# Attention weights transposed in fp32 and split into bf16 halves behind the transposes, and one weight load moved in the queue

### Which function is being tuned?

```python
h = layernorm(x)
q = h @ Wq.T + bq;  k = h @ Wk.T + bk;  v = h @ Wv.T + bv
scores = q @ k.T / sqrt(1024)
sign_mask = sign(scores) + (scores == 0)
masked = where(causal, scores * sign_mask, -inf)     # |scores|, causal
x = x + softmax(masked) @ v @ Wo.T + bo
h = layernorm(x); hp = h shifted by one token (zeros first)
xr = mu_r * h + (1 - mu_r) * hp;  xk = mu_k * h + (1 - mu_k) * hp
x = x + sigmoid(xr @ Wr.T) * (square(relu(xk @ Wk2.T)) @ Wv2.T)
```

### What does the change do?

The second exponential (bf16, high half) and GpSimd's subtraction (low half) are gone, with the tile `phl` and the semaphore `gp_lo`. TensorE transposes the fp32 exponentials instead of the two bf16 halves. ScalarE then copies the transposed fp32 exponentials from PSUM to bf16 (high half), and VectorE subtracts that from the PSUM tile (low half). VectorE takes the maximum of item i ahead of the eviction of item i-1. GpSimd runs `finish` as soon as a query block is accumulated. The 4 MB load of the first feed-forward weight, issued before the first chunk, is issued behind the loads of the fifth.

```diff
@@ -136,7 +136,6 @@
     o_sb = at("o_sb", 96, [128, 4096])
     a_sb = [at(f"a_sb{i}", 112 + 2 * i, [128, 512]) for i in range(2)]
     p_sb = [at(f"p_sb{i}", 116 + 2 * i, [128, 512]) for i in range(2)]
-    phl = [at(f"phl{i}", 120 + 2 * i, [128, 1024], BF16) for i in range(2)]
     pT = [at(f"pT{i}", 124 + 2 * i, [128, 1024], BF16) for i in range(2)]
     js = at("js", 128, [128, 512])
     xb = [at(f"xb{i}", 130 + 4 * i, [128, 1024]) for i in range(2)]
@@ -192,7 +191,6 @@
     dv_st = sem("dv_st")
     ac_p = sem("ac_p")
     ac_hi = sem("ac_hi")
-    gp_lo = sem("gp_lo")
     pe_t = sem("pe_t")
     dv_pt = sem("dv_pt")
     pe_pv = sem("pe_pv")
@@ -404,9 +402,6 @@
         for n in range(2):
             e.dma_start(out=xb[n].ap(), in_=xr3[epi_blk[n]]
                         ).then_inc(xb_ld[n], 16)
-        for w in range(1):
-            e.dma_start(out=f_w[w].ap(), in_=wcd.ap()[w]
-                        ).then_inc(fw_ld[w], 16)
         for n in range(NCK):
             g, j = chunks[n]
             if n + 2 < NCK:
@@ -421,6 +416,9 @@
             if j == g:
                 store_x1(4 * g + 2)
                 store_x1(4 * g + 3)
+            if n == 4:
+                e.dma_start(out=f_w[0].ap(), in_=wcd.ap()[0]
+                            ).then_inc(fw_ld[0], 16)
             if n == NCK - 4:
                 load_xin(e, 0)
 
@@ -605,20 +603,14 @@
 
         def weights_t(i):
             n = items[i][3]
-            e.wait_ge(ac_hi, i + 1)
+            e.wait_ge(ac_p, i + 1)
             if i >= 2:
                 e.wait_ge(dv_pt, i - 1)
-            o = bank(2 + i % 2).bitcast(BF16)
+            o = bank(2 + i % 2)
             for kb in range(n // 128):
-                e.transpose(o[:, kb * 128:(kb + 1) * 128],
-                            phl[i % 2].ap()[:, kb * 128:(kb + 1) * 128],
-                            c_idb.ap())
-            e.wait_ge(gp_lo, i + 1)
-            for kb in range(n // 128):
-                mm = e.transpose(
-                    o[:, 512 + kb * 128:512 + (kb + 1) * 128],
-                    phl[i % 2].ap()[:, 512 + kb * 128:512 + (kb + 1) * 128],
-                    c_idb.ap())
+                mm = e.transpose(o[:, kb * 128:(kb + 1) * 128],
+                                 p_sb[i % 2].ap()[:, kb * 128:(kb + 1) * 128],
+                                 c_idf.ap())
             mm.then_inc(pe_t, 1)
 
         def values(i):
@@ -966,17 +958,10 @@
 
         def weights_out(i):
             n = items[i][3]
-            e.wait_ge(pe_t, i + 1)
-            if i >= 2:
-                e.wait_ge(pe_pv, i - 1)
-            src = bank(2 + i % 2).bitcast(BF16)
-            if n == 512:
-                e.tensor_copy(pT[i % 2].ap(), src).then_inc(dv_pt, 1)
-            else:
-                e.tensor_copy(
-                    bass.AP(pT[i % 2], 0, [[1024, 128], [512, 2], [1, n]]),
-                    src.rearrange("p (h n) -> p h n", h=2)[:, :, 0:n]
-                ).then_inc(dv_pt, 1)
+            e.wait_ge(ac_hi, i + 1)
+            e.tensor_tensor(pT[i % 2].ap()[:, 512:512 + n],
+                            bank(2 + i % 2)[:, 0:n], pT[i % 2].ap()[:, 0:n],
+                            op=OP.subtract).then_inc(dv_pt, 1)
 
         def maximum(i):
             g, j, s, n = items[i]
@@ -1056,10 +1041,10 @@
 
         e.memset(s_car.ap(), 0.0)
         for i in range(NI + 2):
+            if i < NI:
+                maximum(i)
             if 1 <= i <= NI:
                 weights_out(i - 1)
-            if i < NI:
-                maximum(i)
             if i == NI - 1:
                 mix(0, 0)
             if i >= 2:
@@ -1212,6 +1197,15 @@
         e.wait_ge(st_v[0], 32 * NU)
         e.wait_ge(st_v[1], 32 * NU)
         phase = [0] * 4
+
+        def weights_hi(i):
+            n = items[i][3]
+            e.wait_ge(pe_t, i + 1)
+            if i >= 2:
+                e.wait_ge(pe_pv, i - 1)
+            e.copy(pT[i % 2].ap()[:, 0:n], bank(2 + i % 2)[:, 0:n]
+                   ).then_inc(ac_hi, 1)
+
         for i in range(NI):
             g, j, s, n = items[i]
             q = i % 2
@@ -1220,9 +1214,10 @@
             blk = 4 * g + s
             e.activation(a, bank(i % 2)[:, 0:n], AF.Abs, scale=1.0 / 32,
                          bias=s_r.ap()[:, blk:blk + 1]).then_inc(ac_abs, 1)
+            if i >= 1:
+                weights_hi(i - 1)
             e.wait_ge(dv_st, i + 1)
             if i >= 2:
-                e.wait_ge(gp_lo, i - 1)
                 e.wait_ge(pe_t, i - 1)
             if i >= 4:
                 e.wait_ge(dv_o, i - 3)
@@ -1238,10 +1233,9 @@
             e.activation(p_sb[q].ap()[:, 0:n], a, AF.Exp, bias=new,
                          accum_out=s_lp.ap()[:, i % 4:i % 4 + 1]
                          ).then_inc(ac_p, 1)
-            e.activation(phl[q].ap()[:, 0:n], a, AF.Exp, bias=new
-                         ).then_inc(ac_hi, 1)
             if i == NI - 7:
                 sqrt_ln2(e, 0)
+        weights_hi(NI - 1)
 
 
         def mix_hi(u, c):
@@ -1334,17 +1328,8 @@
             e.wait_ge(dv_x1, t + 1)
             e.tensor_tensor(o, o, c_bp.ap(), op=OP.add).then_inc(gp_x1, 1)
 
-        for i in range(NI):
-            n = items[i][3]
-            q = i % 2
-            e.wait_ge(ac_hi, i + 1)
-            if i >= 2:
-                e.wait_ge(pe_t, i - 1)
-            e.tensor_tensor(phl[q].ap()[:, 512:512 + n], p_sb[q].ap()[:, 0:n],
-                            phl[q].ap()[:, 0:n], op=OP.subtract
-                            ).then_inc(gp_lo, 1)
-            if i - 2 in epi_no:
-                finish(epi_no[i - 2])
+        for t in range(NBLK - 2):
+            finish(t)
 
 
         def mix_lo(u, c):
@@ -1360,9 +1345,9 @@
 
         mix_lo(0, 0)
         mix_lo(0, 1)
-        finish(epi_no[NI - 2])
+        finish(NBLK - 2)
         mix_lo(0, 2)
-        finish(epi_no[NI - 1])
+        finish(NBLK - 1)
         for c in range(3, NCH):
             mix_lo(0, c)
         for u in range(NU):
```

### Where does the old version spend its time?

One profiled execution on the slowest core, in us unless ns is written; L12 is line 12 of the kernel. 1 busy time (PEld: TensorE's weight loads), 2 busy tenths in 40 slices (PEclk: granted clock), 3 DMA queues, 4 the chain that ended last, 5 costly groups with the idle time before them and its releaser, 6 DMA issues.

```text
span 3370.0 us, 44058 instructions; the slowest of 8 cores (3362.7 to 3370.0 us)
## 1 busy us (share of the span) xinstructions
PE 3303.1 (98%) x16345; PEld 1588.1 (47%) x16666; DVE 1169.0 (35%) x1977; ACT 694.8 (21%) x1298; POOL 682.3 (20%) x548
## 2 busy tenths in 40 slices
PE   7999999999889999999999999999999999999999
PEld 3444444444444454454444454444444444444444
DVE  7543333321233333232232232236344244244140
ACT  3211111111112222122222222222221221221220
POOL 3146100000121211121121121113333133143141
PEclk9999999999999999999999999999999999999999
DMA  5257422214663525252252243232311021021011
GB/s 171 88 180 261 144 95 91 89 66 153 204 223 133 200 101 186 92 197 100 100 175 101 101 144 123 90 120 74 133 69 64 12 76 50 26 76 44 32 51 38
DMA packets 73647, 376.89 MB, mean 112 GB/s; under 512 B 7648, under 2 KB 7904, under 8 KB 65376
## 3 DMA queue, kind: packets, MB, share of 16 engines
q1 hardware_dynamic: 66096, 348.88, 29.9%
q0 software_dynamic: 6912, 25.17, 2.3%
q10 hardware_dynamic: 432, 0.01, 0.0%
HBM read 277.57 MB, written 96.47 MB: 111 GB/s over the span
## 4 chain that ended last, share of the span: by engine, by line
PE 95%; DMA 2%; DVE 1%; DVEq 1%; issue 1%; POOL 0%; ACT 0%; POOLq 0%; ACTq 0%; SPq 0%
PE ps L641 7%; PE ps L748 7%; PE ps L642 7%; PE ps L600 7%; PE ps L746 7%; PE ps L602 6%; PE ps L747 6%; PE ps L598 6%; PE ps L640 6%; PE ps L560 3%; PE ps L571 3%; PE ps L558 3%; PE ps L577 3%; PE ps L574 3%; PE ps L556 3%; PE ps L696 3%
## 5 line engine op out<-in xcount | busy, mean ns | idle before, releaser
L1343 POOL TENSOR_TENSOR phl<-p_sb,phl 128x512 bf16<-128x512 f32 (+2 forms) x144 | 155.6, 1080 | 1642.2 <-ACT phl L1241 1642.2
L600 PE MATMUL ps<-K,T 128*128 128x512 bf16 (+3 forms) x1151 | 412.9, 361 | 0.6
L602 PE MATMUL ps<-K,T 128*128 128x512 bf16 (+3 forms) x1152 | 413.3, 361 | 0.1
L598 PE MATMUL ps<-K,T 128*128 128x512 bf16 (+3 forms) x1140 | 408.7, 361 | 3.0 <-DVE vS L824 1.8
L641 PE MATMUL ps<-V,pT 128*128 128x512 bf16 x1049 | 399.1, 380 | 6.8 <-issue 0.4
L642 PE MATMUL ps<-V,pT 128*128 128x512 bf16 x1056 | 401.8, 381 | 0.4
L640 PE MATMUL ps<-V,pT 128*128 128x512 bf16 x933 | 355.1, 381 | 1.6 <-DVE pT L976 1.6
L1221 ACT ACTIVATE a_sb<-ps,s_r 128x512 f32<-128x512 f32 (+2 forms) x144 | 93.8, 651 | 866.3 <-PE ps L602 859.7
L1024 DVE SCALAR_TENSOR_TENSOR o_sb<-o_sb,s_al,ps 128x1024 f32<-128x1024 f32 x112 | 143.4, 1280 | 319.3 <-PE ps L642 319.3
L974 DVE COPY pT<-ps 128x1024 bf16<-128x1024 bf16 x120 | 82.9, 691 | 432.2 <-PE ps L618 432.2
L560 PE MATMUL ps<-yT,a_lo 128*128 128x512 bf16 x510 | 193.3, 379 | 0.7
(11 more groups left out here) (166 smaller groups left out, 4845.8 us busy)
## 6 DMA issues: line engine op xcount, KB each, us to landing
K<-kd SPq DMA_DIRECT2D x36, 2048.0 KB, 8.0
V<-vd SPq DMA_DIRECT2D x36, 2048.0 KB, 8.0
xa<-x SPq DMA_DIRECT2D x32, 512.0 KB, 18.0
kd<-yT SPq DMA_DIRECT2D x8, 2048.0 KB, 15.9
td<-tS SPq DMA_DIRECT2D x8, 2048.0 KB, 7.4
vd<-vS SPq DMA_DIRECT2D x32, 512.0 KB, 3.4
T<-td SPq DMA_DIRECT2D x8, 2048.0 KB, 16.7
xb<-x SPq DMA_DIRECT2D x32, 512.0 KB, 10.9
```

The lines of the kernel that those rows point to most:

```text
L598: e.matmul(out, th, hl(kk, k, 0, 0, n), start=(k == 0), stop=False)
L600: e.matmul(out, th, hl(kk, k, 4096, 0, n), start=False, stop=False)
L602: mm = e.matmul(out, tl, hl(kk, k, 0, 0, n), start=False, stop=(k == NCH - 1))
```

### What were the times without the change?

| | us |
|---|---|
| time, median of 3 runs | 3374.16 |
| the profiled execution's own time | 3371.57 |
| its span on the slowest core | 3370.0 |
| TensorE busy | 3303.1 (98%) |
| VectorE busy | 1169.0 (35%) |
| ScalarE busy | 694.8 (21%) |
| GpSimd busy | 682.3 (20%) |
| chain that ended last: TensorE's share | 95% |
| DMA, mean over the span | 112 GB/s |

### What did the forecast say?

The prediction took TensorE to bound the attention stage. Its terms, 15 us at the start + 1 + 1 for the new code - 1 at the load's new place, gave 16 us gained: 3358 us, range 3348 to 3372.

### What happened to the run time?

Change in run time: -0.23%.

The changed kernel takes 3365.37 us (median of 11 runs) against 3374.16 us (median of 11 runs of the kernel before), a ratio of 0.9977 with a 95% interval of 0.9967 to 0.9987. It is faster by 8 us, half of the 16 us that were forecast.

What follows compares the result with a forecast made beforehand.

Steps and rivals of the forecast that it cites:

- 15 us won at the start: Start of attention, to about 944 us and the 20 us behind: moving the weight load removes 9.6 us waits plus 5.2 us clock.
- 2 by the new code: Attention code: two terms of the sum, 1 us each, from the transposes (0 to 2 us) and the shorter chain.
- 1 lost at the load's new place: Behind the fifth chunk: the moved weight load costs 0 to 2 us, entered in the sum as minus 1.
- 0 to 2 us lost: Behind the fifth chunk: the weight meets a DMA share of about 0.42 and a key load wanted a chunk later.
- waits of 8.02 and 1.54 us: TensorE until 944.54 us and just after: waits for the held-back item, then GpSimd; both go, 9.6 us.
- 5.2 us of clock: TensorE behind the 8.02 us wait: clock 0.74 over 20 us, 5.2 us lost, all recovered by the move.
- The shorter chain: Start of attention: the shorter way from scores to transposes trims 1 us.
- waits of 2 to 3 us behind an earlier xb load: Before the 8.02 us wait: these waits, for an xb ahead of the weight in the queue, mostly stay.
- The transposes: TensorE, each full item: four fp32 transposes (0.44 us) replace eight bf16 (about 0.45 us); 0 to 2 us gained over 144 items.
- Copy and subtraction: Between transposes and values: each takes about 0.7 us, within a gap holding a block of scores, over 5 us.
- The feared 0.5 us per item: Strongest opposite case: ScalarE waiting for transposes and fp32 transpose stalls cost 72 us over 144 items, giving 3430 us, 1.7% slower.

### Why was the prediction wrong?

**The outcome and its main cause.** The kernel got faster by 8 us and not 16, because the load of the first feed-forward weight was moved from one diagonal chunk's xb loads to just ahead of another's. With that load one chunk further on, behind these xb loads, and nothing else changed, the kernel took 3353.1 us instead of 3365.2, and the stretch of the trace in which the stall had stood was 11.0 us shorter (156.65 instead of 167.63 us). Taken apart, the new attention code alone, with the weight in front, took 3365.2 us against 3370.7 (5.5 us less), and the move alone, with the old code, 3369.5 against 3371.3 (1.8 us less): 7.3 of the 8 us. The forecast's sum was 15 us won at the start, 2 by the new code and 1 lost at the load's new place; measured, the same terms are 12.5, 5.5 and 10.8, which makes 7.2.

**The step that failed.** The prediction put the cost of the load in its new place at "0 to 2 us lost", by a mean DMA share of 0.42 from 1100 to 1600 us and by a key load that is wanted only a chunk later. The trace has 7.8 us of waiting there, and the item behind the wait took 13.81 us instead of 10.80: 10.8 us lost. The key load indeed had time. The load that had none was xb, the one whose wait the prediction had itself found at 940 us: VectorE stood for it 17.94 us until 1121.91 us in the changed kernel, 16.95 us until 940.11 before. In the fifth chunk's turn SyncE issues a V load and the weight, and in the sixth's, which is diagonal, the next K and T and then the xb loads. An average over 500 us can't show that; the order of the program does. The Trainium skill, in "DMA: Bandwidth & Descriptors", section "Queues, rings and completion order", says that each DMA engine consumes the descriptors of one queue in ring order; the trace agrees, as the xb data came 13.8 us earlier once the 4 MB stood behind it.

**What the move takes away at the start.** Forecast: the waits of 8.02 and 1.54 us and 5.2 us of clock go, 15 us, with xb landing near 928 us. The mechanism was right: the xb product ran at 927.30 us in the changed kernel, and TensorE did not wait for it. The size was too large by 2 us. The 5.2 us of clock were a mean over a stretch in which TensorE also stood still, so part of the wait was counted twice; the item behind the wait was 3.0 us late for the clock, which makes 12.5 us. With the move alone TensorE came from the landing of the T load to the second query group in 68.54 us instead of 81.01, 12.5 us less.

**The shorter chain.** Forecast: 1 us, with waits of 2 to 3 us behind an earlier xb load that mostly stay. Measured: the code alone is worth 5.5 us, 1.0 of it between the long items. The earlier waits did not stay: the kernel before stood 2.12 us for ScalarE at 916.04 us and 0.68 for GpSimd at 917.05, and the new code has neither, wherever the load stands. The prediction left them because their xb load stood ahead of the weight and would come no sooner; that was so (VectorE's xb product ran at 909.73 us before and at 910.74 in the changed kernel), but the shorter way from there to the transposes was enough. From the landing of the T load to the second query group the new code with the weight in front took 77.65 us, 3.4 less than before. So gain that the prediction left out here made up for part of the loss that it left out at the load's new place; that the time came out only 7 us above the forecast is in part luck. The wait for the T load itself grew from 1.0 to 4.4 us, since TensorE now came to it sooner while the load landed as before (TensorE resumed at 908.59 and 908.90 us). A wait that ends with a fixed landing swallows what is gained ahead of it.

**The transposes.** Forecast: four fp32 ones cost what eight bf16 ones do, 0 to 2 us gained. Right: items follow at 10.80 us (10.81 before), and over the last 1060 us of attention 1.0 us was gained. The size came from the same instruction elsewhere in the trace of before, 0.44 us for four: an fp32 one takes 0.11 us, a bf16 one 0.057. The Trainium skill, in "TensorE: Matmul & The Clock Gate", section "Terms", says that trn2 has a transpose mode that is 4 times faster for FP32. No run here has fp32 transposes with and without it, so the factor isn't tested.

**Copy and subtraction.** Forecast: 0.7 us each, hidden behind a block of scores. Measured 577 and 685 ns, and the only wait for them is 1.3 us at the very end, where before it was 1.6. The feared 0.5 us per item for ScalarE waiting on the transposes did not come.

### What carries over to other kernels?

A large load that nothing needs soon should be placed by what stands behind it in its queue, not by the mean load of the stretch: put it just behind the last small load that a consumer waits for, and as far as possible ahead of the next. When a wait has been traced to such a load, look for every other place where that same small load is issued before choosing the new one. A stretch's lost clock must not be added to its idle time without a look at where the clock was low. And work taken off engines beside the critical one (157 us of GpSimd here) is worth only what the critical engine had waited for it.

### What did the hardware show unexpectedly?

A wait of 7.8 us costs TensorE more than itself: behind it twelve products ran 0.43 us apart instead of 0.22, for over 5 us, and the item came out 3.0 us late. The wait of 8.0 us in the kernel before cost 3.0 us in the same way. The clock had already fallen in the wait (0.59 from 1120 to 1125 us, without a product), which costs nothing by itself. So a stall that TensorE sees for 8 us is worth about 11 us of the kernel's time; the marker shows 10.4 and 11.0 us for it in the two pairs of traces that differ by the load's place, and the run with the load one chunk later gained 10 to 12 us.
